# Filter mixing inside the Gauss attention, and spectral filters made in wider groups

## The diff under test

The filter phase is gone. Its loads, gate and mixing go into the Gauss attention (gate at samples 3 to 7, one mixing step behind each of samples 8 to 23, now on all 128 partitions, so the copy to the upper half falls away). The filters' spectra are made in the recurrence, one block in every four steps. `u` and `t5` stay in SBUF instead of going through DRAM. The transforms of `u` go between the parts of the convolution's first group, and their copies are shared by ScalarE and VectorE. Groups are now of 16, 16, 32, 32 and 32 frequencies; a part of a 32-frequency group has 4 output channels and matmuls of 128 columns. Products are written into the place of the even frequencies' spectra.

```diff
 def gauss_attention_phase(nc, d, wx, gram, w):
+            def set_weights(m):
+                if m == 3: ...
+                if m == 5: ...
+                if m == 6: ...
+                if m == 7: ...
+            def mix_filters(piece, i):
+                if i == 0:
+                    dve.wait_ge(m_loaded[piece % 2], 16 * (piece // 2 + 1))
+                chain.sync()
+                dst = w.mats[:, piece * EP:(piece + 1) * EP]
+                src = m_in[:, piece % 2, i, :].rearrange("p (e d) -> p e d", d=C)
+                if i == 0:
+                    chain.mark(dve.tensor_scalar(dst, src, ws[:, 0:1], None, ALU.mult))
+                elif i < SETS - 1:
+                    chain.mark(dve.scalar_tensor_tensor(out=dst, in0=src, scalar=ws[:, i:i + 1], in1=dst, op0=ALU.mult, op1=ALU.add))
+                else:
+                    dve.scalar_tensor_tensor(out=dst, in0=src, scalar=ws[:, i:i + 1], in1=dst, op0=ALU.mult, op1=ALU.add)\
+                        .then_inc(S["pieces"], 1)
...
                 if m:
                     normalise(1, m - 1)
+                if m < FIRST_PIECE:
+                    set_weights(m)
+                elif m < FIRST_PIECE + PIECES * SETS:
+                    mix_filters((m - FIRST_PIECE) // SETS, (m - FIRST_PIECE) % SETS)
...
 def recurrence_phase(nc, d, wx, gram, states, w):
+            def spectrum(i):
+                if i >= 2:
+                    pe.wait_ge(S["taken"], i - 1)
+                for half in range(2):
+                    cols = slice(half * NF, (half + 1) * NF)
+                    rows = slice(half * ROWS_F, (half + 1) * ROWS_F)
+                    if i:
+                        pe.matmul(spare[i % 2][rows, 0:NF], w.phis[:, i - 1, :], w.basis[:, 0, cols], start=True, stop=False)
+                    pe.matmul(spare[i % 2][rows, 0:NF], w.phis[:, i, :], w.basis[:, 1, cols], start=(i == 0), stop=True)
...
                     if ahead < 2 * STEPS // QUAD and s % QUAD < 2:
                         for g in range(GROUPS):
                             bulk(ahead // (STEPS // QUAD), g, ahead % (STEPS // QUAD), s % QUAD)
+                    if s % QUAD == 2:
+                        spectrum(n // QUAD)
+                    if s % QUAD == 3:
+                        top_frequency(n // QUAD)
...
-def filter_phase(nc, d, mats, psi, psi_top, active, spec):
...
-def convolution_phase(nc, mats, psi, psi_top, spec, product):
-    EQ = 8
-    PARTS = C // EQ
+def convolution_phase(nc, w, spec, product):
+    GROUPS = ((0, 1), (1, 1), (2, 2), (4, 2), (6, 2))
     BANKS = 2
+    def shape(g):
+        first, blocks = GROUPS[g]
+        return first, blocks, blocks * FB // 2, 8 // blocks, C * blocks // 8
...
-                for x in range(EQ):
+                for x in range(eq):
                     for par in range(2):
                         for part in range(2):
                             rows, to = slice(part * C, (part + 1) * C), (part + par) % 2 * C
-                            t = pe.matmul(made[n % BANKS][par][to:to + C, x], mats[rows, q * EQ + x, :], psi[rows, g, par],
-                                          start=True, stop=True)
+                            t = pe.matmul(made_tile(g, n, par)[to:to + C, x], mats[rows, q * eq + x, :],
+                                          psi[rows, par, :, first * FB // 2:first * FB // 2 + half], start=True, stop=True)
...
+            def transform(b, h):
+                if b:
+                    pe.wait_ge(S[f"spec{h}"], b)
+                for n in range(NBLK // 2):
+                    for ri in range(2):
+                        t = pe.matmul(spectra[h][ri * C:(ri + 1) * C, n, :], u[:, b, h * (NBLK // 2) + n, :], dft[:, ri, :],
+                                      start=True, stop=True)
+                t.then_inc(S[f"dft{h}"], 1)
+            for q in range(MADE[1]):
                 make(0, q)
+                transform(q // 2, q % 2)
+                if q == MADE[1] - 3:
+                    for e in range(C):
+                        t = pe.matmul(top[:, e, :], mats[0:C, e, :], psi_top.ap(), start=True, stop=True)
+                    t.then_inc(S["top"], 1)
+            for h in range(2):
+                pe.wait_ge(S[f"spec{h}"], OWN)
+            for g in range(len(GROUPS)):
+                for pairs, parts in steps(g):
+                    for q in parts:
                         make(g + 1, q)
+                    for pair in pairs:
+                        multiply(g, pair)
```

More of the change, by code:

```diff
@@ L43 @@
 NF = 128
-FG = 16
-NFG = NF // FG
+FB = 16
+NFB = NF // FB
 class Chain:
@@ L885, in _, with __init__, sb, gauss_attention_phase @@
             t.then_inc(S["x2_last"], 1)
-def gauss_attention_phase(nc, d, wx, gram):
+class Spectral:
+    SETS, EP = 4, 16
+    PIECES = C // EP
+    def __init__(self, nc, ctx):
+        def sb(name, shape, dt=F32):
+            return ctx.enter_context(nc.sbuf_tensor("w_" + name, shape, dt))
+        self.active = sb("active", [P, NBLK])
+        self.mats = sb("mats", [P, C, C])
+        self.psi = sb("psi", [P, 2, NBLK, NF // 2])
+        self.psi_top = sb("psi_top", [ROWS_F, NBLK])
+        self.phis = sb("phis", [P, NBLK, ROWS_F])
+        self.basis = sb("basis", [P, 2, 2 * NF + 1])
+        self.dft = sb("dft", [P, 2, NF])
+        self.u = sb("u", [P, OWN, NT, C])
+        self.t5 = sb("t5", [P, OWN, NT, C])
+def gauss_attention_phase(nc, d, wx, gram, w):
     KB = T // P
@@ L941, in gauss_attention_phase @@
         t3 = sb("t3", [P, 2, NT, C])
+        SETS, EP, PIECES = w.SETS, w.EP, w.PIECES
+        FIRST_PIECE = 8
+        m_in = sb("m_in", [P, 2, SETS, EP * C])
+        alt = sb("alt", [P, 1])
+        sigma = sb("sigma", [P, 1])
+        quarter = sb("quarter", [P, 1])
+        logits = sb("logits", [P, 2, SETS])
+        covers = sb("covers", [P, NBLK, SETS])
+        gate = sb("gate", [P, 8, SETS])
+        one = sb("one", [P, 8])
+        prod = sb("prod", [P, NBLK, SETS])
+        ws = sb("ws", [P, SETS])
         consts = sem("consts")
+        filter_consts = sem("filter_consts")
+        m_loaded = [sem(f"m_loaded{k}") for k in range(2)]
         x2_loaded = [sem(f"x2_loaded{k}") for k in range(SLOTS)]
@@ L976, in _, with load_piece @@
             load(1)
+            def load_piece(piece):
+                if piece >= 2:
+                    sp.wait_ge(S["pieces"], piece - 1)
+                sp.dma_start(m_in[:, piece % 2], d["stu_m"][:, :, piece * EP * C:(piece + 1) * EP * C]).then_inc(m_loaded[piece % 2], 16)
             for m in range(ALL):
@@ L982, in _ @@
                     load(m + 2)
+                if m == 2:
+                    for dst, src in filter_loads:
+                        sp.dma_start(dst, d[src]).then_inc(filter_consts, 16)
+                if m in (4, 5):
+                    load_piece(m - 4)
+                if m in (FIRST_PIECE + SETS + 3, FIRST_PIECE + 2 * SETS + 3):
+                    load_piece(2 + (m - FIRST_PIECE) // SETS - 1)
                 if 0 < m <= OWN:
@@ L1013, in residual, with root @@
                     .then_inc(S["t3_ready"], 1)
+            def root():
+                pool.memset(quarter.ap(), 0.25).then_inc(S["quarter"], 1)
+                pool.wait_ge(S["quarter"], 1)
+                pool.wait_ge(filter_consts, FILTER_CONSTS)
+                pool.tensor_tensor(one[:, 0:1], sigma.ap(), quarter.ap(), ALU.pow).then_inc(S["root"], 1)
             for m in range(2):
@@ L1021, in _ @@
                 last, start = m == ALL - 1, m + 2 < ALL
+                if m == 4:
+                    root()
                 if not last:
@@ L1309, in next_w @@
                 t.then_inc(S["wx_ev"], 1)
+            def set_weights(m):
+                if m == 3:
+                    dve.wait_ge(filter_consts, FILTER_CONSTS)
+                    dve.tensor_scalar(w.phis[:, :, SPECTRAL:2 * SPECTRAL], w.phis[:, :, 0:SPECTRAL], alt[:, 0:1], None, ALU.mult)
+                    chain.link(dve.tensor_tensor(gate[:, 0], logits[:, 0], logits[:, 1], ALU.add))
+                    chain.link(dve.tensor_reduce(one[:, 1:2], gate[:, 0], X, ALU.max))
+                    dve.tensor_scalar(gate[:, 1], gate[:, 0], one[:, 1:2], None, ALU.subtract).then_inc(S["gate_top"], 1)
+                if m == 5:
+                    dve.wait_ge(S["gate_exp"], 1)
+                    chain.link(dve.tensor_reduce(one[:, 2:3], gate[:, 2], X, ALU.add))
+                    chain.link(dve.reciprocal(one[:, 3:4], one[:, 2:3]))
+                    chain.link(dve.tensor_scalar(gate[:, 3], gate[:, 2], one[:, 3:4], None, ALU.mult))
+                    chain.link(dve.tensor_reduce(one[:, 4:5], gate[:, 3], X, ALU.max))
+                    chain.link(dve.tensor_scalar(gate[:, 4], gate[:, 3], one[:, 4:5], None, ALU.is_equal))
+                    chain.link(dve.tensor_copy(gate[:, 5], gate[:, 4]))
+                    chain.link(dve.tensor_copy(one[:, 5:6], gate[:, 4, 0:1]))
+                if m == 6:
+                    for i in range(1, SETS):
```

(196 more changed lines are left out.)

208 lines of the change are left out of this document (23 added, 185 removed).

## The computation

```python
t = t + L2_attn(ln(t))          # Gauss attention
t = t + L2_ffn(ln(t))           # recurrence
t = t + L3_attn(ln(t))          # causal attention
u = ln(t)
def spectral(u, sigma, phi, Mpp, Mpm):
    U_plus, U_minus = stu_conv(phi, u, 4096)          # causal convolutions by FFT
    s = sigma ** 0.25
    return einsum('btkd,k,kde->bte', U_plus, s, Mpp) + einsum('btkd,k,kde->bte', U_minus, s, Mpm)
# set i sees the first T // (1, 2, 4, 8)[i] tokens
weights = y_hard - y_soft + y_soft                    # y_soft = softmax(log_weights + gumbel)
t = t + sum_i weights[i] * (spectral_i(u) + taps_i(u))
```

## Where the time went without the edit

| what | value |
|---|---|
| measured, median of 3 | 1948.19 us |
| the profiled execution | 1944.69 us |
| its span on the slowest core (core 3) | 1942.9 us |
| spans of the 8 cores | 1927.7 to 1942.9 us |
| busy share of TensorE, VectorE, ScalarE, GpSimd | 87%, 61%, 56%, 29% |
| mean granted clock, core 3 | 0.921 |

### Its profile

One profiled execution on the slowest core, in us unless ns is written; L12 is line 12 of the kernel. 1 busy time (PEld: TensorE's weight loads), 2 busy tenths in 40 slices (PEclk: granted clock), 3 DMA queues, 4 the chain that ended last, 5 costly groups with the idle time before them and its releaser, 6 DMA issues. The chain is left out here.

```text
span 1942.9 us, 47216 instructions; the slowest of 8 cores (1927.7 to 1942.9 us)
## 1 busy us (share of the span) xinstructions
PE 1689.2 (87%) x20650; PEld 971.3 (50%) x20650; DVE 1179.0 (61%) x2353; ACT 1095.4 (56%) x1454; POOL 557.1 (29%) x429
## 2 busy tenths in 40 slices
PE   3999999999998299999999999995468998458887
PEld 1666666666665134333333333333223554457776
DVE  4777777777775357777777777751266671434442
ACT  1455555555555087788888787881214565254552
POOL 0044344244244333444444444431130000200000
PEclk9999999999999599999999999997657899568997
DMA  6323422422400100000000000000163210300002
GB/s 168 94 59 72 103 59 66 108 59 67 107 13 23 40 12 23 22 12 17 12 13 16 12 17 12 17 1 4 30 103 56 46 24 19 92 3 4 4 5 49
DMA packets 92197, 80.70 MB, mean 42 GB/s; under 512 B 71320, under 2 KB 74136, under 8 KB 90952
## 3 DMA queue, kind: packets, MB, share of 16 engines
q1 hardware_dynamic: 91988, 77.64, 17.7%
HBM read 61.79 MB, written 15.83 MB: 40 GB/s over the span
## 5 line engine op out<-in xcount | busy, mean ns | idle before, releaser
L1205 ACT ACTIVATE b_e<-b_scores,b_k 128x1024 f32<-128x1024 f32 x256 | 270.9, 1109 | 156.8 <-PE b_scores L1129 155.5
L1129 PE MATMUL b_scores<-b_qa,b_ka 64*128 64x512 f32 x1024 | 256.8, 620 | 2.3 <-DVE b_k L1271 2.3
L1214 ACT ACTIVATE b_e<-b_e 128x2048 f32<-128x2048 f32 x128 | 244.6, 1911 | 10.4
L1136 PE MATMUL b_attn<-b_e,b_xn 128*64 128x512 f32 x1024 | 247.9, 605 | 1.5 <-ACT b_e L1214 1.5
L1002 POOL TENSOR_TENSOR b_st<-b_st,b_minus_half 128x8 f32<-128x8 f32 x64 | 105.0, 1641 | 180.0 <-DVE b_st L1239 180.0
L2606 DVE COPY g_filt<-g_made 128x512 f32<-128x512 f32 x64 | 82.3, 1333 | 115.8 <-PE g_made L2560 115.7
L1136 PEld LDWEIGHTS b_attn<-b_e,b_xn 128*64 128x64 f32 x1024 | 62.1, 136 | 172.0 <-issue 129.4
L1129 PEld LDWEIGHTS b_scores<-b_qa,b_ka 64*128 64x128 f32 x1024 | 88.9, 187 | 110.5 <-issue 102.7
L2210 DVE TENSOR_REDUCE c_top<-c_rows 128x1 f32<-128x512 f32 (+3 forms) x192 | 102.1, 554 | 51.9 <-PE c_rows L1880 32.8
L2606 ACT COPY g_filt<-g_made 128x512 f32<-128x512 f32 x64 | 82.8, 1362 | 89.0 <-PE g_made L2560 88.9
L2103 ACT ACTIVATE c_p<-c_keys 128x512 f32<-128x512 f32 (+3 forms) x192 | 89.9, 491 | 73.5 <-PE c_keys L1899 47.2
(11 more groups left out here) (355 smaller groups left out, 3483.8 us busy)
## 6 DMA issues: line engine op xcount, KB each, us to landing
a_image<-xp_dram SPq DMA_DIRECT2D x64, 289.0 KB, 8.8
a_xs<-xc_dram SPq DMA_DIRECT2D x16, 512.0 KB, 7.2
a_xr<-x_dram SPq DMA_DIRECT2D x32, 256.0 KB, 10.2
x_scratch<-a_x SPq DMA_DIRECT2D x32, 256.0 KB, 3.2
b_x2in<-x_scratch SPq DMA_DIRECT2D x32, 256.0 KB, 2.6
bounce_scratch<-c_parts SPq DMA_DIRECT2D x8, 384.0 KB, 4.4
c_qs<-bounce_scratch SPq DMA_DIRECT2D x24, 128.0 KB, 5.1
f_m_in<-stu_m_dram SPq DMA_DIRECT2D x4, 560.0 KB
```

The lines of the kernel that those rows point to most:

```text
L1129: t = pe.matmul(scores[:, kb % 2, h * HT:(h + 1) * HT], ka[rows, m % 2, kb * P:(kb + 1) * P], qa[rows, m % 2, :], start=True, stop=True)
L1136: t = pe.matmul(attn[h * C:(h + 1) * C, m % 2, :], xn[:, m % 3, token_block(kb), :], e2[:, kb % 4, h * HT:(h + 1) * HT], start=(kb == 0), ...
L1205: act.activation(e1[:, kb % 4], scores[:, kb % 2], ACT.Exp, bias=k2[:, m % 2, kb * 32:kb * 32 + 1]).then_inc(S["e1"], 1)
L1214: act.activation(e2[:, pair], e1[:, pair], ACT.Exp).then_inc(S["e2"], 2)
```

## Timing with the edit

Change in run time: -4.1%.

The changed kernel takes 1868.03 us (median of 4, 1867.49 to 1869.37) against 1947.54 us: ratio 0.9589, 95% interval 0.9572 to 0.9605, 79.5 us less. The forecast was 1899 us, between 1874 and 1918; the direction was right and the gain is 31 us larger. The profiled execution took 1867.49 us, its slowest span is 1865.7 us (core 4).

What follows compares the result with a forecast made beforehand. The prediction took TensorE to order everything from behind the causal attention to the end. It summed 1948 - 43 (filter stage) - 16 (convolution) + 11 (paid back) = 1900 us, and predicted 1899 us, 1874 to 1918.

Steps and rivals of the forecast that it cites:

- The filter stage off the path: Behind the causal attention: without waiting for filter loads, gating and mixing, multiplying begins near 1709 instead of 1752, 43 us earlier.
- The convolution: In the product stretch: 1536 fewer records; longer matmuls gain 0 to 17 us, with fewer issue gaps and group starts 16 us.
- the issue gaps: In the convolution: fewer issue gaps and group starts save "some", unpriced separately within the 16 us.
- The recurrence: TensorE is in order and nearly full there, so eight spectra made between its steps add about 8 us.
- The Gauss attention: Sixteen mixing steps of up to 1.28 us enter VectorE's queue, which has slack there; 3 us expected.
- The strongest case against the change: About 1971 us: mixing delays keys (26 us), recurrence pays 16, first group saves only 25, long matmuls lose 6; slower 0.03.

## Review

### Why the prediction missed the size of the gain

The kernel became 79.5 us faster for two reasons of like size. TensorE no longer sits idle while the filters are prepared (on core 3, 50.1 us between the causal attention's last keys and the first product), and its product stretch, which had been held up by the arrival of its own instructions, takes 41.9 us less (168.8 against 126.9 us). With what other phases pay back, core 3's span fell by 83.6 us. The prediction's sum had 48 us (43 and 16 saved, 11 paid back); of the 36 us that it missed on core 3, 26 are in the convolution.

**The filter stage off the path: foreseen.** The prediction put the first product 43 us earlier, from the loads, gating and mixing that TensorE waited for; 50.1 us came. On core 3 the first make starts at 1672.24 us and the first product at 1710.30: 38.1 us for the matmuls of the filters' top frequency, the first group and the transforms, where 42 had been summed. The other 3 us are an earlier start, 18.6 us behind the last keys where the forecast start of 1667 us left 21.8. The granted clock of 0.74 from 1660 to 1710 us lies between half speed (1.2 GHz), at which the matmuls of the top frequency had run before (0.50), and full speed (2.4 GHz).

**The convolution: this step failed, by size.** It said that longer matmuls gain 0 to 17 us and that, with some from fewer issue gaps and group starts, 16 us would be saved. 41.9 us were. The matmuls' own part was inside its bounds: two parts take 1.98 us instead of 2.39, and 24 steps' worth of them make 10 us. (It read the 18.7 ns of a short record as a third of what 64 columns cost one after another; by its own figures, 64 of 256 columns in 0.27 us, that is 67.5 ns, and 18.7 is nearer a quarter.) The term that failed is the issue gaps, which had no price of their own. The trace before had 29.2 us of idle time in 37 waits put down to issue, 26.7 us of it in the product stretch, and there it belonged to the number of instructions: 16 KB packets of instructions landed 3.7 us apart on the mean, each gap came 127 or 128 records (or twice that) after the one ahead of it, and each ended 1.3 to 1.6 us after a packet had landed. A step of the convolution (two parts of the next filters, two pairs of products) had 192 records, 4.4 us of matmuls; it took 5.5 us on the mean (from 1761.33 to 1904.72 us, 26 steps; 1.5 packets of 3.7 us). The step of 128 records needs 3.88 us and waits for no instructions.

With narrow groups put back in the changed kernel the waits for issue were 29.5 us again and the time 1905.25 us; with the wide groups kept and only their matmuls cut in two, the product stretch was 162.1 us, against 162.8 with narrow groups and 126.9 with whole matmuls. With half the makes left out, short matmuls that need 3.2 us per 128 records still took 3.74. So the width is worth 36 us of the product stretch: 24 us less waiting for instructions (29.5 to 5.2; a wait of 3.2 us for the last transform's copy is in both), 3 us more waiting for copies of made filters, and 14 us less matmul time (136.5 to 122.1 us busy), 10 of them the shorter makes above; the mean granted clock of the stretch also rose, from 0.95 to 0.97. The remaining 6 us of the 41.9 (168.8 to 162.8) came with the move, while the clock went from 0.91 to 0.95: TensorE's idle time in the stretch stayed (26.9 and 26.5 us), and its busy time on the same matmuls fell from 142.1 to 136.5. Before, products began on a TensorE that had been at 0.50 shortly ahead of them. That the clock alone made these 6 us was not tested.

**The recurrence: too dear.** 8 us were expected for the spectra between its steps; the phase grew by 2.8 us. A spectrum and its top frequency take about 0.9 us of TensorE (0.59 and 0.32 from start to start), so the size was near; but the three steps that they stand in last 2.65 us instead of 2.15: the extra matmuls partly fill time that the alternation with ScalarE leaves (TensorE's idle time in the phase falls from 3.0 to 0.9 us).

**The Gauss attention: too cheap.** 3 us were expected because VectorE is not full there; 8.4 us came. A sample with a 1278 ns mixing step lasts 20.19 us instead of 19.67, twelve times (6.2 us); three samples around the gate's small chains are 0.7, 1.5 and 1.1 us longer, and the first ones were 1.1 us shorter. The share of busy time (73% on VectorE) hid that the step sits in front of copies that TensorE needs, in a phase where TensorE was busy without a break.

**Not foreseen:** the causal attention's keys take 3.9 us less. `u` and `t5` are no longer stored and fetched, the waits for loads of keys fall from 6.1 to 4.2 us, and the mean granted clock of the stretch rises from 0.92 to 0.94; which of these did it was not tested.

The paybacks of the two phases came to 11.2 us, which is what the sum had for them (11), but by luck: 8 and 3 were each wrong by 5, in opposite directions. The strongest case against the change, 1971 us, priced them at 42 us and had a loss of 6 us from long matmuls, where they gained.

### What to carry to other kernels

Idle time of TensorE put down to "issue" is worth counting in records: when gaps come after a fixed number of records, and each ends at the same distance behind the landing of an instruction packet, the number of matmuls is the bound, and making the same columns with fewer, longer matmuls pays twice. Put the columns per weight load up until a block of 128 records takes longer than a packet's period (about 3.7 us here), and no further for this purpose. Work moved into an engine with a quarter of its time free still costs what it delays in that engine's order: the place to try is behind the copies that the bottleneck waits for, not in front (not tried here).

### What the runs showed of the hardware

While a long run of short matmuls was under way, 16 KB packets of TensorE's instructions landed 3.3 to 4.2 us apart in the kernel before, 3.7 us on the mean, and TensorE went on 1.3 to 1.6 us after a landing; with half the makes left out the blocks still began 3.74 us apart on the mean. That is a pace of about 29 ns per weight load and matmul (3.7 us over 128), against the 18.1 ns that the 64x64 matmuls of 64 columns took inside a block at full clock (2.32 us over 128 records, from start to start). Doubling their columns cost only 12 ns more each (1.91 us over 64 records, from start to start, 29.8 ns), so twice the columns fit under the same arrival of instructions. What sets the packets' pace stays open.
